# A macaron block (FFN, state-space mixer, FFN): four engines' call lists reordered, PSUM banks dealt anew

## The edit

The calls of TensorE, ScalarE, VectorE and GpSimd are put in another order, and the banks are dealt anew so that each bank's order agrees with it. No operation is added, removed or moved to another engine; the DMA list stays.

```diff
@@ -91,19 +91,20 @@
 NBANK = 8
 
 PSUM_FILLS = [
-    [("T", 0), ("L1", 0, 1), ("L1", 0, 2), ("L2", 0, 0, 0), ("L1", 1, 3), ("BC", 0), ("DEC", 0, 0, 1), ("X", 1, 0)],
-    [("L1", 0, 0), ("L1", 0, 3), ("L1", 1, 1), ("T", 2), ("DT", 0), ("L2", 1, 1, 1), ("G", 0, 0), ("SB", 1),
-     ("SUM", 1), ("O", 0, 1), ("PX", 1, 0), ("HP", 1), ("O", 1, 0), ("L2", 2, 1, 1)],
-    [("T", 1), ("L2", 0, 1, 1), ("L2", 1, 0, 0), ("X", 0, 1), ("PX", 0, 1), ("O", 0, 0), ("CPT", 1), ("Y", 1, 0),
-     ("L1", 2, 3), ("L2", 2, 1, 0)],
-    [("L2", 0, 1, 0), ("L2", 1, 1, 0), ("L2", 1, 0, 1), ("DEC", 0, 1, 1), ("DT", 1), ("X", 1, 1), ("PX", 1, 1),
-     ("L1", 2, 0), ("L1", 2, 2), ("O", 1, 1), ("L2", 2, 0, 1), ("L1", 3, 3), ("L2", 3, 1, 1)],
-    [("L1", 1, 0), ("L2", 0, 0, 1), ("L1", 1, 2), ("X", 0, 0), ("BC", 1), ("G", 1, 0), ("DEC", 1, 1, 1), ("L1", 2, 1),
-     ("Y", 1, 1), ("MS", 1, 0), ("MS", 1, 1), ("L2", 2, 0, 0), ("L1", 3, 2), ("L2", 3, 0, 0)],
-    [("SB", 0), ("G", 0, 1), ("CPT", 0), ("Y", 0, 0), ("MS", 0, 0), ("MS", 0, 1)],
-    [("SUM", 0), ("DEC", 0, 1, 0), ("DEC", 1, 0, 1), ("DEC", 1, 0, 0), ("T", 4), ("L1", 3, 0), ("L2", 3, 0, 1)],
-    [("T", 3), ("DEC", 0, 0, 0), ("PX", 0, 0), ("HP", 0), ("Y", 0, 1), ("G", 1, 1), ("DEC", 1, 1, 0), ("T", 5),
-     ("L1", 3, 1), ("L2", 3, 1, 0)],
+    [("T", 0), ("L1", 0, 1), ("L1", 1, 1), ("L2", 0, 0, 1), ("L2", 1, 0, 1), ("X", 0, 1), ("BC", 1), ("MS", 0, 1),
+     ("DEC", 1, 0, 0), ("L1", 2, 2), ("O", 1, 0), ("T", 5), ("L1", 3, 2)],
+    [("L1", 0, 0), ("T", 1), ("L1", 1, 0), ("DT", 0), ("L2", 1, 1, 0), ("DEC", 0, 1, 0), ("DEC", 0, 0, 0),
+     ("O", 0, 1), ("DEC", 1, 1, 1), ("Y", 1, 0), ("MS", 1, 0), ("O", 1, 1), ("L2", 2, 1, 1), ("L2", 3, 0, 1)],
+    [("L1", 0, 2), ("L2", 0, 1, 0), ("BC", 0), ("L2", 1, 1, 1), ("G", 0, 1), ("SUM", 0), ("Y", 0, 0), ("MS", 0, 0),
+     ("O", 0, 0), ("DEC", 1, 1, 0), ("PX", 1, 1), ("L2", 2, 1, 0)],
+    [("L1", 0, 3), ("L1", 1, 2), ("L1", 1, 3), ("T", 2), ("X", 0, 0), ("DEC", 0, 1, 1), ("DT", 1), ("HP", 0),
+     ("Y", 0, 1), ("G", 1, 0), ("L1", 3, 3), ("L2", 3, 1, 1)],
+    [("L2", 0, 0, 0), ("L2", 0, 1, 1), ("L2", 1, 0, 0), ("DEC", 0, 0, 1), ("G", 0, 0), ("PX", 0, 1), ("CPT", 0),
+     ("X", 1, 1), ("T", 4), ("L1", 2, 0), ("L2", 3, 1, 0)],
+    [("SB", 0), ("X", 1, 0), ("SUM", 1), ("L1", 2, 1), ("L2", 2, 0, 0)],
+    [("T", 3), ("PX", 0, 0), ("G", 1, 1), ("SB", 1), ("PX", 1, 0), ("HP", 1), ("L2", 2, 0, 1)],
+    [("DEC", 1, 0, 1), ("CPT", 1), ("Y", 1, 1), ("L1", 2, 3), ("MS", 1, 1), ("L1", 3, 0), ("L1", 3, 1),
+     ("L2", 3, 0, 0)],
 ]
...
@@ -1000,104 +1001,106 @@
 
...
                 pe_warm(pe, n)
             pe_first(pe, 0, 0)
             pe_first(pe, 0, 1)
+            pe_first(pe, 0, 2)
+            pe_turn(pe, 1)
             pe_first(pe, 0, 3)
-            pe_turn(pe, 1)
-            pe_first(pe, 0, 2)
+            pe_first(pe, 1, 1)
+            pe_first(pe, 1, 0)
             pe_second(pe, 0, 1, 0)
-            pe_first(pe, 1, 0)
+            pe_second(pe, 0, 0, 0)
+            pe_first(pe, 1, 2)
+            pe_second(pe, 0, 0, 1)
             pe_second(pe, 0, 1, 1)
-            pe_second(pe, 0, 0, 0)
-            pe_second(pe, 0, 0, 1)
-            pe_first(pe, 1, 1)
-            pe_second(pe, 0, 1, 2)
             pe_second(pe, 0, 0, 2)
             pe_second(pe, 0, 0, 3)
+            pe_second(pe, 0, 1, 2)
             pe_second(pe, 0, 1, 3)
             pe_first(pe, 1, 3)
...
             pe_dt(pe, 1)
             pe_px(pe, 0, 1)
+            pe_pair(pe, 1, 'X', 0)
+            pe_y(pe, 0, 0)
             pe_cpt(pe, 0)
-            pe_px(pe, 0, 0)
-            pe_pair(pe, 1, "X", 1)
             pe_state(pe, 0)
-            pe_y(pe, 0, 0)
             pe_y(pe, 0, 1)
-            pe_pair(pe, 1, "G", 0)
-            pe_pair(pe, 1, "G", 1)
-            pe_bc(pe, 1)
+            pe_pair(pe, 1, 'X', 1)
+            pe_pair(pe, 1, 'G', 0)
             pe_ms(pe, 0, 0)
+            pe_pair(pe, 1, 'G', 1)
             pe_out(pe, 0, 0)
             pe_ms(pe, 0, 1)
+            pe_out(pe, 0, 1)
+            pe_decay(pe, 1, 1, 0)
+            pe_decay(pe, 1, 0, 0)
+            pe_decay(pe, 1, 1, 1)
             pe_sums(pe, 1)
             pe_decay(pe, 1, 0, 1)
-            pe_out(pe, 0, 1)
-            pe_decay(pe, 1, 0, 0)
+            pe_turn(pe, 4)
+            pe_bc(pe, 1)
+            pe_px(pe, 1, 1)
             pe_px(pe, 1, 0)
+            pe_first(pe, 2, 0)
+            pe_first(pe, 2, 1)
+            pe_state(pe, 1)
             pe_cpt(pe, 1)
-            pe_decay(pe, 1, 1, 1)
-            pe_px(pe, 1, 1)
-            pe_state(pe, 1)
-            pe_decay(pe, 1, 1, 0)
-            pe_turn(pe, 4)
+            pe_first(pe, 2, 2)
             pe_y(pe, 1, 0)
-            pe_first(pe, 2, 1)
-            pe_first(pe, 2, 0)
+            pe_second(pe, 2, 0, 0)
+            pe_second(pe, 2, 1, 0)
             pe_y(pe, 1, 1)
+            pe_second(pe, 2, 0, 1)
+            pe_second(pe, 2, 0, 2)
             pe_first(pe, 2, 3)
-            pe_first(pe, 2, 2)
             pe_ms(pe, 1, 0)
             pe_out(pe, 1, 0)
             pe_ms(pe, 1, 1)
...
@@ -1105,89 +1108,89 @@
         def _(a):
             act_warm(a)
             act_wa_hi(a, 0)
...
-            act_bias_hi(a)
             act_wb_hi(a, 0)
             act_hidden(a, 0, 1)
+            act_xt_hi(a, 1)
             act_wb_hi(a, 1)
-            act_hidden_hi(a, 0, 1)
-            act_xt_hi(a, 1)
             act_wb_hi(a, 2)
             act_hidden(a, 0, 2)
+            act_hidden_hi(a, 0, 1)
+            act_hidden_hi(a, 0, 2)
+            act_wb_hi(a, 3)
+            act_hidden(a, 0, 3)
             act_wi_hi(a, 0)
-            act_wb_hi(a, 3)
-            act_hidden_hi(a, 0, 2)
+            act_hidden_hi(a, 0, 3)
             act_wi_hi(a, 1)
-            act_hidden(a, 0, 3)
+            act_hidden(a, 1, 0)
+            act_hidden(a, 1, 1)
+            act_hidden_hi(a, 1, 0)
+            act_clip(a)
+            act_hidden_hi(a, 1, 1)
             act_wi_hi(a, 2)
-            act_hidden_hi(a, 0, 3)
-            act_hidden(a, 1, 0)
-            act_hidden_hi(a, 1, 0)
-            act_hidden(a, 1, 1)
-            act_wi_hi(a, 3)
-            act_hidden_hi(a, 1, 1)
...
+            act_e(a, 0)
+            act_wi_hi(a, 4)
+            act_wo_hi(a)
             act_conv(a, 0, 3)
             act_conv(a, 0, 4)
+            act_dA(a, 0)
+            act_silu_bc(a, 0)
             act_normed(a, 3)
-            act_decays(a, 0)
             act_bc(a, 0)
+            act_silu_x(a, 0, 0)
             act_xt_hi(a, 3)
-            act_silu_x(a, 0, 0)
+            act_silu_x(a, 0, 1)
+            act_gate(a, 0, 1)
+            act_gate(a, 0, 0)
             act_dt_rows(a, 1)
             act_conv(a, 1, 0)
-            act_silu_x(a, 0, 1)
-            act_gate(a, 0, 1)
+            act_decays(a, 0)
+            act_conv(a, 1, 1)
+            act_cpt(a, 0)
             act_e(a, 1)
-            act_cpt(a, 0)
-            act_conv(a, 1, 1)
             act_conv(a, 1, 2)
-            act_gate(a, 0, 0)
+            act_square(a, 0, 0)
+            act_y_hi(a, 0, 0)
+            act_square(a, 0, 1)
             act_conv(a, 1, 3)
             act_conv(a, 1, 4)
-            act_square(a, 0, 0)
+            act_y_hi(a, 0, 1)
+            act_dA(a, 1)
             act_silu_bc(a, 1)
-            act_y_hi(a, 0, 0)
-            act_square(a, 0, 1)
-            act_y_hi(a, 0, 1)
-            act_bc(a, 1)
-            act_dA(a, 1)
-            act_decays(a, 1)
+            act_gate(a, 1, 1)
             act_silu_x(a, 1, 0)
             act_silu_x(a, 1, 1)
+            act_xt_hi(a, 4)
+            act_bc(a, 1)
             act_gate(a, 1, 0)
+            act_decays(a, 1)
+            act_hidden(a, 2, 0)
+            act_hidden_hi(a, 2, 0)
+            act_hidden(a, 2, 1)
+            act_hidden_hi(a, 2, 1)
+            act_hidden(a, 2, 2)
             act_cpt(a, 1)
-            act_gate(a, 1, 1)
-            act_xt_hi(a, 4)
-            act_hidden(a, 2, 1)
+            act_hidden_hi(a, 2, 2)
             act_y_hi(a, 1, 0)
             act_square(a, 1, 0)
-            act_hidden(a, 2, 0)
-            act_hidden_hi(a, 2, 0)
             act_square(a, 1, 1)
-            act_hidden_hi(a, 2, 1)
             act_y_hi(a, 1, 1)
-            act_hidden(a, 2, 2)
-            act_hidden_hi(a, 2, 2)
             act_hidden(a, 2, 3)
             act_hidden_hi(a, 2, 3)
             act_xt_hi(a, 5)
@@ -1208,172 +1211,172 @@
...
+            dve_dt_step(v, 1, 5)
+            dve_skip(v, 0, 1)
+            dve_dt_step(v, 1, 6)
             dve_tap(v, 1, 1, 1)
-            dve_dt_step(v, 1, 4)
-            dve_skip(v, 0, 0)
+            dve_dt_step(v, 1, 7)
+            dve_gated(v, 0, 1)
+            dve_dt_step(v, 1, 8)
+            dve_tap(v, 1, 1, 2)
...
             dve_dt_step(v, 1, 11)
-            dve_mean_square(v, 0, 0)
-            dve_tap(v, 1, 3, 3)
+            dve_tap(v, 1, 2, 3)
+            dve_mean_square(v, 0, 1)
```

(250 more changed lines are left out.)

13 lines of the change are left out of this document (1 added, 12 removed).

## The computation

```python
def ffn(x):                      # two experts, the gate picks one of them per token
    top = argmax(softmax(x @ Wg.T))
    out0 = gelu(x @ W0a.T + b0a) @ W0b.T + b0b        # 256 -> 512 -> 256
    out1 = relu(x @ W1a.T + b1a) @ W1b.T + b1b
    return where(top == 0, out0, out1)

def mixer(u):                    # 8 heads of 64, 16 states
    gate, xBC, dt = split(u @ W_in)                   # 512, 544, 8
    x, B, C = split(silu(causal_conv4(xBC) + conv_b))
    dt = softplus(dt + dt_bias); dA = exp(-dt * exp(A_log))
    h[t] = h[t-1] * dA[t] + dt[t] * x[t] outer B[t]   # over 256 tokens
    y = (h[t] @ C[t] + D_skip * x) * silu(gate)
    return (y * rsqrt(mean(y * y) + eps) * norm_w) @ W_out

x = x + 0.5 * ffn(layernorm(x))
x = x + mixer(layernorm(x))
x = x + 0.5 * ffn(layernorm(x))
```

## Where the time went without the edit

| | |
|---|---|
| measured time | 116.45 us median of 3 (116.25 to 116.93) |
| profiled execution | 116.74 us; its spans 112.5 to 115.0 us |
| TensorE busy in the slowest core | 97.6 us (85% of the span) |
| VectorE busy | 88.3 us (77%) |
| ScalarE busy | 69.1 us (60%) |
| GpSimd busy | 48.1 us (42%) |

### Its profile

How to read it: one execution, slowest core, us unless ns; L and a number is a source line. 1 busy time by engine, 2 the same in 40 slices (tenths; PEclk the granted TensorE clock), 3 DMA queues, 4 the chain that set the end, 5 groups by cost and what they waited for, 6 DMA issues and landing times.

```text
span 115.0 us, 2198 instructions; the slowest of 8 cores (112.5 to 115.0 us)
## 1 busy us (share of the span) xinstructions
PE 97.6 (85%) x769; PEld 87.8 (76%) x769; DVE 88.3 (77%) x204; ACT 69.1 (60%) x132; POOL 48.1 (42%) x56
## 2 busy tenths in 40 slices
PE   6809988699698998999864995975999999999990
PEld 4407977699698997898741994854888999999990
DVE  0517899479984699999999999999994796266451
ACT  5007697396976696789579773882447870259500
POOL 5200334099130790665990496764408552000000
PEclk9995899999999999999999999999599999999999
DMA  3899998200000000000000000000000000002002
GB/s 92 84 247 296 322 328 278 119 9 0 0 3 3 6 0 0 0 0 6 0 0 0 0 0 0 9 0 0 3 0 6 0 0 0 0 6 85 6 0 91
DMA packets 2894, 5.74 MB, mean 50 GB/s; under 512 B 450, under 2 KB 1602, under 8 KB 2756
## 3 DMA queue, kind: packets, MB, share of 16 engines
q1 hardware_dynamic: 2884, 5.61, 17.4%
HBM read 5.08 MB, written 0.52 MB: 49 GB/s over the span
## 4 chain that ended last, share of the span: by engine, by line
DVE 34%; PE 31%; DMA 12%; issue 11%; SPq 6%; ACT 3%; POOL 1%; DVEq 0%
PE bank L265 25%; DMA stage_io<-in_win 12%; DVE acc L605 5%; DVE decay L781 4%; PE bank L881 2%; DVE dec L701 2%; DVE dtv L711 2%; DVE hid_lo L501 2%; DVE X L549 2%; DVE eA L673 2%; DVE st L367 2%; ACT acc L589 1%; DVE wgr L456 1%; DVE M L798 1%; DVE dtv L668 1%
## 5 line engine op out<-in xcount | busy, mean ns | idle before, releaser
L265 PE MATMUL bank<-xt_hi,wa_hi 128*128 128x256 f32 x64 | 18.1, 304 | 0.9 <-DVE part L542 0.9
L265 PE MATMUL bank<-wb_hi,hid_hi 128*128 128x256 f32 x64 | 18.2, 284 | 0.3 <-DVE wb_lo L309 0.3
L265 PE MATMUL bank<-wb_lo,hid_hi 128*128 128x256 f32 x64 | 17.9, 279 | 0.0
L488 ACT ACTIVATE hidf<-bank,prm 128x256 f32<-128x256 f32 x32 | 13.3, 469 | 7.5 <-PE bank L265 4.9
L265 PE MATMUL bank<-wb_hi,hid_lo 128*128 128x256 f32 x64 | 17.9, 279 | 0.0
L265 PE MATMUL bank<-xt_hi,wa_lo 128*128 128x256 f32 x64 | 17.2, 290 | 0.0
L265 PEld LDWEIGHTS bank<-xt_hi,wa_hi 128*128 128x128 f32 x64 | 12.9, 202 | 2.2 <-DVE part L542 1.1
L501 DVE TENSOR_TENSOR hid_lo<-hidf,hid_hi 128x512 fp32r<-128x512 f32 x14 | 11.4, 812 | 4.2 <-ACT hid_hi L495 4.2
L265 PE MATMUL bank<-xt_lo,wa_hi 128*128 128x256 f32 x64 | 13.3, 289 | 0.9 <-DVE xt_lo L437 0.9
L605 DVE SCALAR_TENSOR_TENSOR acc<-bank,prm,acc 128x255 f32<-128x255 f32 (+5 forms) x30 | 13.6, 466 | 0.0
L265 PEld LDWEIGHTS bank<-xt_hi,wa_lo 128*128 128x128 f32 x64 | 12.8, 200 | 0.0
(11 more groups left out here) (136 smaller groups left out, 255.8 us busy)
## 6 DMA issues: line engine op xcount, KB each, us to landing
stage_io<-in_win SPq DMA_DIRECT2D x1, 1152.0 KB, 13.8
stage_ab<-in_wa SPq DMA_DIRECT2D x4, 256.0 KB, 6.8
stage_ab<-in_wb SPq DMA_DIRECT2D x2, 512.0 KB, 9.1
X<-in_x SPq DMA_DIRECT2D x4, 128.0 KB, 4.3
stage_io<-in_wout SPq DMA_DIRECT2D x1, 512.0 KB, 14.6
out<-X SPq DMA_DIRECT2D x4, 128.0 KB, 1.7
cst<-in_cst SPq DMA_DIRECT2D x1, 384.5 KB, 14.1
wgr<-in_wg SPq DMA_DIRECT2D x1, 256.0 KB, 7.5
```

Source lines behind the costliest of these rows:

```text
L265: ins = pe.matmul(dst, lhs(a, k), rhs(b, k), start=begin and n == 0, stop=end and n == len(passes) - 1)
L488: ins = a.activation(hidf[n % 2][:, m, :], src[:, m * SEQ:(m + 1) * SEQ], func, bias=prm[:, Q_B0 + 2 * p + m:Q_B0 + 2 * p + m + 1])
```

## Timing with the edit

Run time went down by 2.6%.

| | before | after |
|---|---|---|
| measured time | 116.69 us median of 4 (116.25 to 117.0) | 113.72 us median of 4 (113.29 to 118.08) |
| ratio | | 0.974, 95% interval 0.9695 to 0.9784 |
| profiled execution | 116.74 us; its spans 112.5 to 115.0 us | 113.74 us; its spans 110.2 to 111.9 us |
| TensorE busy, slowest core | 97.6 us | 97.0 us |
| VectorE busy, slowest core | 88.3 us | 81.8 us |

What follows compares the result with a forecast made beforehand. Three limits in turn: the head waiting for weights, VectorE from 60 to 80 us, TensorE from 80 us. 116.45 - 2 (last block) - 1 (head) + 0.8 (late work) gave about 114.2 us, range 112.3 to 117.0.

Steps and rivals of the forecast that it cites:

- the two gains in the sum: Last block: last stage begins sooner, counted as 2 us; head: earlier weight split on ScalarE, counted as 1 us.
- VectorE is busy 9.9 to 10.0 us in every 10: Second of three successive limits, from 60 to 80 us, while TensorE falls to 6.8; only gaps can change.
- the last stage can begin 2 to 3 us sooner: Last block: transposed input's low split near 77 us, up-projections fill TensorE's 3.2 us idle time; counted 2 us.
- the head gives perhaps 1 us: Head: ScalarE splits the last down-projection weight before its 2.7 us projection-weight wait; perhaps 1 us reaches the VectorE block.
- three table loads less are worth nothing: ScalarE: fewer exponential/SiLU changes save three table loads of 1.28 us; it has slack, so nothing counted.
- late outputs and decays cost 0.8 us: Charge of 0.8 us: sequence 2's late decay exponentials, two GpSimd matrices behind them, GpSimd reciprocal root behind a hidden-layer split.
- a new gap may lower the clock: Rival: delayed outputs and late decays open gaps in TensorE's last run, lowering its clock; 117.5 us; chance of slower 0.20.

## Review

### Why the time came out near the forecast and most of its steps did not

The forecast was 114.2 us, faster by about 2%, and 113.72 us was measured (ratio 0.974). The sum agreed; its terms did not, and that the 2.2 us counted came near the 3.0 us measured is luck: the two gains in the sum weren't there, and the one that was there wasn't in the sum.

**The main cause: VectorE's small softplus steps no longer stand behind GpSimd.** Before, steps on 16 columns that take 0.16 us lasted 1.82, 1.25 and 0.92 us, each until a GpSimd operation ended. With the three GpSimd operations that they waited for made short (two low splits of y, one of the output weights) and no call moved, the old order took 113.39 instead of 116.23 us (ratio 0.9767, 0.9696 to 0.9837), which is the whole gain. In the change the stretch from ScalarE's copy of the softplus rows of sequence 1 to VectorE's last softplus step on them shrank from 19.5 to 15.2 us (medians of the cores), and from the decay exponential behind it to the kernel's last addition next to nothing was won: 40.5 and 40.2 us. The forecast had no term for this. It took "VectorE is busy 9.9 to 10.0 us in every 10", between 60 and 80 us, for work, and the same 204 instructions then were busy 81.8 instead of 88.3 us. The rows were there to be seen: 1.82 us for a step on 128 x 16 elements in the old trace.

**That the last stage can begin 2 to 3 us sooner, worth 2 us: wrong.** The input of the last up-projections was indeed ready sooner, 73.4 instead of 80.9 us, and TensorE filled its idle time with them. But with the new lists only behind the softplus, and the input 3.6 us sooner (77.3 us), the kernel took 116.66 us, ratio 1.0013 (0.9971 to 1.0055). The up-projections drawn ahead of the mixer's outputs put these later, and the last addition came at 112.2 instead of 111.6 us. The forecast took all of TensorE's 3.2 us of idle time from 70 to 80 us for room. From the exponential to its last matmul TensorE was idle 2.9 us before and 1.7 us in the change (core 1), so 1.2 us of it were filled; but 0.9 us more of its work stood behind the exponential in the new order (37.9 instead of 37.1 us), which leaves 0.3 us. Work drawn forward helps only by the gap that it fills on the engine that ends last; for the rest it changes places with work that the end also needs.

**That the head gives perhaps 1 us: not there, the rows came later.** ScalarE's 2.7 us wait for the projection weights did go, yet the softplus rows of sequence 1 came 1.2 us later than before (52.4 instead of 51.2 us), those of sequence 0 0.6 us later (37.1 instead of 36.5 us). With the old lists up to there, two other runs had the rows of sequence 1 at 51.6 us, so the later start is 0.7 to 1.2 us. A part of it may be work that the new order does earlier: on core 1 VectorE had 2.5 us of decay scans of sequence 0 in the stretch before and 0.8 us in the change, the others ahead of it. What else in the new head costs time wasn't taken apart.

**That three table loads less are worth nothing: this held, as far as it can be told.** The loads went from 10 to 7. A kernel with the new lists up to the softplus and the old ones behind it, but with the exponential ahead of SiLU, had six and took 116.22 us (ratio 1.000, 0.993 to 1.007). But a load costs when it stands between the softplus and its exponential: with the new lists up to the softplus and the old ones behind it, the exponential ended 2.8 us behind the softplus (70.4 against 67.6 us), a load of 1.28 us being part of that, and the gain was gone (116.51 us, ratio 1.0019, 0.9976 to 1.0063). Neither half of the new lists thus gained anything alone. The first half is where the time is made (softplus at 67.6 us); the second makes none but has to take over what the first one wins: exponential at once, then SiLU, the copy of the scores behind it. In the two kernels that lost the gain the clock fell as well. With the exponential early, cores with one half-speed piece of 3.4 us took 42.1 us from there to the end and those with two pieces 43.4 to 44.2 us, so 1.3 us or more of the 3 us lost went with the clock; what the order alone costs there isn't shown.

**That late outputs and decays cost 0.8 us, and that a new gap may lower the clock: the charge can't be told apart within the 40 us that stayed, and the clock went the other way.** Before, five of the eight cores had a piece at half speed (1.2 instead of 2.4 GHz) from about 60 us on, 3.4 to 6.8 us long, and their stretch took 19.5 us, against 18.4 us on the three others. Ahead of it TensorE had been idle half the time, mostly waiting for VectorE, which was held. Windows of core 2 before (TensorE, weight load, VectorE, ScalarE, GpSimd busy us and count; clock granted to TensorE, DMA share, GB/s), and a wait of TensorE on that core:

```profile
56.00:60.00 4.00, 2.00 (x29) 1.31 (x27) 4.00 (x6) 3.20 (x8) 3.01 (x2) 1.00 0.00 0
60.00:66.00 6.00, 5.34 (x25) 3.54 (x26) 4.28 (x13) 3.77 (x8) 2.47 (x3) 0.51 0.00 0
```

```profile
60.66 2.05 PE L877 MATMUL bank<-cpt,hst 128*128 128x512 f32 x2 [1.58 <-DVE hst L850]
```

TensorE busy 2.00 of 4 us, then a granted clock of 0.51, while VectorE, full until then, was busy 4.28 of 6 us. Idle time alone doesn't tell which core falls: cores 1 and 5, with TensorE busy 1.64 and 1.56 of the same 4 us, kept the full clock. In the change TensorE was busy 3.06 of them on core 1, and no core has such a piece between 25 and 105 us. With the three GpSimd operations short, none had it at 60 us either. The medians thus make a sum: a shorter stretch on VectorE at full clock 3.2 us (18.4 to 15.2), the clock 1.1 us (19.5 to 18.4), the later start -1.2 us, together 3.1 us, as measured at the exponential. Of the 3.2 us, the steps held behind GpSimd are more than all: on core 1 they lost 5.3 us before and 1.3 us in the change. What else differs there nearly cancels: 1.7 us of scans went ahead of the stretch, against 1.3 us of new waits for ScalarE and TensorE and one convolution tap more (0.6 us).

**One call shows it both ways.** GpSimd's low split of the output weights, 2.4 us, moved ahead of the first matrices in the old kernel, shortened the stretch by 1.8 us (by 0.8 us where cores at full clock are compared) and gave 115.89 us (ratio 0.9946, 0.9906 to 0.9986). Put back behind them in the new kernel, it stretched a step from 0.17 to 1.35 us, the stretch by 1.1 us, and the last addition came 1.2 us later, with 113.96 us measured (ratio to before 0.9801, 0.9725 to 0.9876); that time by itself lies within the uncertainty of the change's.

### What to carry to other kernels

When VectorE looks full, list its instructions by size and mark those that last several times longer than their like: if each ends with a GpSimd operation, much of the busy time is waiting, and long GpSimd operations belong beside VectorE's reads of PSUM, not beside chains of small steps in SBUF. Where a chain crosses engines, look at what stands ahead of the next link in that engine's list before counting a gain, since three microseconds won on VectorE vanished twice behind it, once in ScalarE's queue and once in that queue and at a lower clock. To price a reordering, cut it in two at a moment that both orders share, and follow that moment on every core, with the clock of each beside it: medians over cores at two clocks mix two effects.
